# A gated mixture of experts feeding a recurrence: eight chunks of plain fp32 products in place of four chunks of split ones

**Trace summary.** The page is one execution under the profiler, slowest core; times in us unless marked ns, Lnnn a source line. Parts: engine busy times, 40 slices in busy tenths (PEclk is TensorE's granted clock), DMA queues, the critical chain, the costliest instruction groups (busy, mean ns, idle before and its releaser), DMA issues.

```text
span 226.9 us, 7474 instructions; the slowest of 8 cores (225.0 to 226.9 us)
## 1 busy us (share of the span) xinstructions
PE 222.0 (98%) x3050; PEld 196.5 (87%) x3050; DVE 104.5 (46%) x446; ACT 105.1 (46%) x636; POOL 1.6 (1%) x11
## 2 busy tenths in 40 slices
PE   7999998999999999999999999999999999999996
PEld 6899887898888888888888888888888888888885
DVE  1388661267777454545554555454542222222221
ACT  3346510277777444455554455555543333333331
POOL 2000000000000000000000000000000000000000
PEclk9996999999999999999999999999999999999999
DMA  4997036000000000520000001000000010000010
GB/s 118 294 268 264 1 105 269 3 4 0 3 3 0 6 3 0 129 108 3 1 3 4 0 3 51 0 3 3 0 6 3 3 46 3 3 0 3 4 35 14
DMA packets 5126, 10.04 MB, mean 44 GB/s; under 512 B 818, under 2 KB 2276, under 8 KB 4708
## 3 DMA queue, kind: packets, MB, share of 16 engines
q1 hardware_dynamic: 4948, 9.47, 12.9%
q10 hardware_dynamic: 144, 0.09, 0.1%
HBM read 8.48 MB, written 1.07 MB: 42 GB/s over the span
## 4 chain that ended last, share of the span: by engine, by line
PE 97%; DVE 1%; issue 0%; ACT 0%; POOL 0%; DVEq 0%; POOLq 0%
PE up L432 40%; PE rec L432 33%; PE acc L432 22%; PE spare L432 2%; DVE x L1015 0%; DVE gate_parts L943 0%; DVE gate_parts L940 0%; DVE hs_first L988 0%; DVE x L1050 0%; POOL ones L835 0%; ACT spare L797 0%; PE rec L459 0%; ACT state_parts L791 0%; POOL probe L834 0%; DVEq L987 0%
## 5 line engine op out<-in xcount | busy, mean ns | idle before, releaser
L1055 DVE TENSOR_TENSOR state_parts<-spare,state_parts 128x8 f16<-128x8 f32 x255 | 42.5, 167 | 99.8 <-ACT spare L797 99.8
L797 ACT ACTIVATE spare<-rec 128x8 f32<-128x8 f32 x256 | 41.5, 162 | 91.7 <-PE rec L432 91.7
L432 PE MATMUL rec<-state_parts,wh_hi 128*128 128x8 f16 (+1 forms) x1036 | 65.4, 169 | 0.2 <-ACT spare L797 0.2
L432 PE MATMUL rec<-state_parts,wh_lo 128*128 128x4 f16 x1020 | 64.5, 168 | 0.0
L432 PEld LDWEIGHTS rec<-state_parts,wh_lo 128*128 128x128 f16 x1020 | 42.1, 96 | 20.4
L791 ACT ACTIVATE state_parts<-rec 128x8 f16<-128x8 f32 x255 | 44.1, 173 | 11.5 <-PE rec L432 11.5
L432 PE MATMUL up<-ones 128*128 128x256 f32 x233 | 47.2, 307 | 0.0
L432 PEld LDWEIGHTS rec<-state_parts,wh_hi 128*128 128x128 f16 x1036 | 42.8, 96 | 0.4 <-issue 0.4
L432 PEld LDWEIGHTS up<-ones 128*128 128x128 f32 x233 | 32.7, 188 | 0.0
L432 PE MATMUL up<-x_hi,w_hi 128*128 128x256 f32 x124 | 31.9, 317 | 0.6 <-DVE hs_first L988 0.6
L432 PE MATMUL up<-x_lo,w_hi 128*128 128x256 f32 x124 | 30.1, 302 | 0.0
(11 more groups left out here) (94 smaller groups left out, 181.4 us busy)
## 6 DMA issues: line engine op xcount, KB each, us to landing
w_raw<-w_in SPq DMA_DIRECT2D x14, 256.0 KB, 8.7
gate_bc<-scratch SPq DMA_DIRECT2D x3, 1024.0 KB, 6.1
x<-x_in SPq DMA_DIRECT2D x4, 256.0 KB, 7.5
out<-x SPq DMA_DIRECT2D x6, 128.0 KB, 2.0
w_raw<-w_in SPq DMA_DIRECT2D x2, 128.0 KB, 3.7
small<-s_in SPq DMA_DIRECT2D x1, 256.0 KB, 10.0
out<-x SPq DMA_DIRECT2D x2, 96.0 KB, 1.9
small<-s_in ACTq DMA_DIRECT2D x1, 92.0 KB, 3.6
```

Source lines behind the costliest of these rows:

```text
L432: return pe.matmul(dst, w, v, start=start, stop=stop, skip_group_check=True)
L797: act.activation(state(t), z(t), ACT.Tanh, scale=1.0 / Z_SCALE).then_inc(h_done, 1)
L1055: dve.tensor_tensor(low_part(t), state(t), high_part(t), ALU.subtract).then_inc(h_lo_done, 1)
```

**Old kernel.**

| what | value |
|---|---|
| three timed runs | 229.69, 233.32, 233.47 us (median 233.32) |
| span of the profiled execution, slowest core | 226.9 us (cores 225.0 to 226.9) |
| TensorE busy | 222.0 us (98%) |
| VectorE, ScalarE busy | 104.5 us, 105.1 us (46% each) |
| share of the chain that ended last | TensorE 97% |
| granted TensorE clock, mean of each core | 0.992 to 1.000 |
| first state of the recurrence to last | 41.7 to 223.0 us |

**Computes.**

```python
x = x + moe(x, cond)        # per token: 256 -> shared 512 (silu gate) + 2 of 8 experts of 128 (gelu) -> 256
x = x + rnn(x, cond)        # 256 steps along time

# moe
shared = (silu(x @ sw1.T) * (x @ sw3.T)) @ sw2.T
s = sigmoid(x @ router_w.T + cond @ router_t_w.T)
_, idx = top_k(s + router_bias, 2)
combine = gates of the two, s / sum(s), zero for the other six
routed = sum_e combine[:, e] * (gelu(x @ rw1[e].T) @ rw2[e].T)
moe = (shared + routed) / 3

# rnn: h0 = cond
xW = x @ Wx + b
h[t] = tanh(h[t-1] @ Wh + xW[t])
```

**Change tried.** Eight chunks of 32 steps (128 tokens) instead of four of 64. All splits of x, weights, hidden activations and x1 are gone: each large product of every chunk is one plain fp32 matmul of 128 columns. The table gives a step four "passes", where a large product counts two and a bias product one, in an order that the new `plan` makes from a model of when the other engines are done. Fillers of ones come only once all D blocks are placed, as many as budget is left. Chunk 0's 128 tokens are routed alone (group A), the other seven tiles as group B, whose gates are turned at step 1 of the recurrence. The weights are loaded in another order, x in two transfers, and a chunk is stored in one transfer. The recurrence itself, `weights_low`, `weights_high`, the two tanhs and the subtraction, stays as it is.

```diff
-STEPS = 64
+STEPS = 32
-UNIT_MMS = 6
+UNIT_MMS = KT
-RATE, INPUT_RATE = 3, 2
-MORE_STEPS = 8
+HEAD, PASSES, BACKLOG, DVE_LAG = 4, 4, 4, 2
+EXTRA = {14: 2, 24: 2}
...
+    for t in range(-1, TIME - 1):
+        budget = HEAD if t < 0 else PASSES + EXTRA.get(t, 0)
+        while budget > 0:
+            if inputs and inputs[0][0] <= t:
+                _, c, n = inputs.pop(0)
+                assert t <= c * STEPS - 3, (c, t)
+                pe[t].append((c, "I", n))
+                budget -= 1 if n < BIAS_MMS else 2
+                continue
...
+            c, unit, n = current.pop(0)
+            pe[t].append((c, unit, n))
+            budget -= 2
...
+        idle[t] = budget // 2 if next_d[0] == CHUNKS else 0
...
 FIRST_PE = (
-    "T0 T1 time_bias logits0 T2 T3 T4 T5 logits1 logits2 logits3 D0 T6 T7 D1 T8 D2 T9 T10 D3 T11 T12 "
-    "turn_gates0 turn_gates1 T13 spread0 T14 spread1 T15 spread2 spread3 D4 D5 D6 D7 start D8 D9 D10 D11 inputs"
+    "T0 T1 time_bias logits0 T2 T3 T4 D0 T5 T6 D1 T7 D2 D3 logits1 T8 T9 turn_gates T10 spread0 spread1 T11 D4 T12 "
+    "D5 T13 D6 T14 D7 T15 D8 start D9 D10 D11 inputs"
 ).split()
...
+            def up_mm(c, i, k):
...
+                ins = mm(up_bank(c, i), w_raw[:, col:col + P], x[:, c, k, :], k == 0, k == KT - 1)
...
+            def down_mm(c, b, m):
...
+                ins = mm(acc[:, m, :], w_raw[:, col:col + P], hs[b][:, :], b == 0 and m == 0, b == BLOCKS - 1)
...
             for t in range(TIME - 1):
                 weights_low(t)
                 weights_high(t)
-                for c in range(1, CHUNKS):
-                    moe(c, t)
-                for _ in range(IDLE_STEPS.count(t)):
-                    mm(up[0][:, 0:TOK], ones[:, 0:P], ones[:, :], True)
+                moe(t)
+                if t == TURN_STEP:
+                    turn_later_gates()
+                for _ in range(IDLE[t]):
+                    mm(up[0][:, 0:2 * P], ones[:, 0:P], ones[:, :], True)
```

More of the change, by code:

```diff
@@ L42 @@
 S_COLS = WH + KT * DIM
[L45 to L50, removed]
+ALL_TILES = CHUNKS
+LATER_TILES = ALL_TILES - 1
+LOGIT_OPS, ROUTE_OPS = 1, 21
+ROUTED = (ROUTE_OPS + 2, ROUTE_OPS + 1)
 UP_BANKS = 3
-UNITS = ("T0 T1 T2 T3 T4 T5 D0 T6 T7 D1 T8 D2 T9 D3 T10 T11 D4 T12 D5 T13 D6 T14 D7 T15 "
-         "D8 D9 D10 D11").split()
+UNITS = ("T0 T1 T2 T3 T4 D0 T5 T6 D1 T7 T8 D2 T9 D3 T10 D4 T11 D5 T12 D6 T13 D7 T14 D8 T15 "
+         "D9 D10 D11").split()
 UNIT_COLS = KT * P
-UNIT_MMS = 6
-CHUNK_MMS = len(UNITS) * UNIT_MMS
-LOADS = [u.split() for u in ("T0", "T1", "T2 T3", "T4 T5", "T6 T7", "D0 D1", "T8 T9", "D2 D3", "T10 T11", "T12 T13",
-                             "T14 T15", "D4 D5", "D6 D7", "D8 D9", "D10 D11")]
+UNIT_MMS = KT
+LOADS = [u.split() for u in ("T0", "T1", "T2 T3", "T4 T5", "D0 T6", "T7 D1", "D2 D3", "T8 T9", "T10 T11", "D4 T12",
+                             "D5 T13", "T14 D6", "T15 D7", "D8 D9", "D10 D11")]
 PLACES = [u for piece in LOADS for u in piece]
@@ L72 @@
 PIECES = list(zip(_ends, _ends[1:])) + [(WX, W_COLS)]
-X_AFTER = 4
+X_AFTER, WX_AFTER, WH_AFTER = 7, 12, 13
 def place(unit):
     return PLACES.index(unit) * UNIT_COLS
[L81 to L86, removed]
 GROUP = 16
@@ L95 @@
 BIAS_MMS = KT
-INPUT_MMS = BIAS_MMS * 3 * KT
-INPUT_LAG = 3
-AHEAD, BEHIND = 2, 4
+INPUT_MMS = BIAS_MMS + KT * KT
+INPUT_LAG = 2
 WARM_UPS = 10
+HEAD, PASSES, BACKLOG, DVE_LAG = 4, 4, 4, 2
+EXTRA = {14: 2, 24: 2}
 def plan():
[L109 to L126, removed]
@@ L172 @@
[L172 to L190, removed]
+    pe = {t: [] for t in range(-1, TIME - 1)}
@@ new lines, in plan, with free_from @@
+    act, dve, idle = {}, {}, {}
+    made, squashed, halved, multiplied, added = {}, {}, {}, {}, {0: -4}
+    next_t, next_d, current = [1, 0], [1, 0], []
+    next_squash, next_half, next_product = [1, 0], [1, 0], [1, 0]
+    inputs, last = [], {}
+    def free_from(c, tile):
+        if c == 0:
+            return -4
+        if tile >= 2 * SHARED:
+            return squashed.get((c, tile - SHARED), TIME) + 1
+        return (multiplied if tile % 2 else halved).get((c, tile // 2), TIME) + DVE_LAG
@@ new lines, in on @@
+    def on(place, size):
+        place[1] += 1
+        if place[1] == size:
+            place[0], place[1] = place[0] + 1, 0
+    for t in range(-1, TIME - 1):
[7 more added lines that the diff above has]
+                continue
+            if budget < 2:
+                break
+            if not current:
+                (ct, tile), (cd, b) = next_t, next_d
+                can_t = ct < CHUNKS and free_from(*divmod(ct * TILES + tile - UP_BANKS, TILES)) <= t
+                waiting = [i for i in range(b, BLOCKS) if multiplied.get((cd, i), TIME) + DVE_LAG <= t]
+                can_d = cd < CHUNKS and bool(waiting) and (b > 0 or added.get(cd - 1, TIME) + DVE_LAG <= t)
+                if can_d and (len(waiting) >= BACKLOG or not can_t or ct > cd):
+                    current = [(cd, f"D{b}", n) for n in range(UNIT_MMS)]
+                    on(next_d, BLOCKS)
+                elif can_t:
+                    current = [(ct, f"T{tile}", n) for n in range(UNIT_MMS)]
+                    on(next_t, TILES)
+                else:
+                    break
+            c, unit, n = current.pop(0)
+            pe[t].append((c, unit, n))
+            budget -= 2
+            if n == UNIT_MMS - 1:
+                if unit[0] == "T":
+                    made[c, int(unit[1:])] = t
+                elif unit == f"D{BLOCKS - 1}":
+                    last[c] = t
+                    inputs += [(t + INPUT_LAG, c, i) for i in range(INPUT_MMS)]
+        idle[t] = budget // 2 if next_d[0] == CHUNKS else 0
+        c, b = next_squash
+        if made.get((c, 2 * b if b < SHARED else b + SHARED), TIME) < t:
+            act.setdefault(t, []).append(("squash", c, b))
+            squashed[c, b] = t
+            on(next_squash, BLOCKS)
+        for c, at in last.items():
+            if at == t - 1:
+                dve[t] = [("residual", c, k) for k in range(KT)]
+                added[c] = t
+        room = 2 - len(dve.get(t, ())) - (t % GROUP == ADD_SLOT)
+        c, b = next_product
+        value = made.get((c, 2 * b + 1), TIME) if b < SHARED else t - 1
+        ready = halved.get((c, b), TIME) < t if b < SHARED else squashed.get((c, b), TIME) <= t
+        if room > 0 and ready and value < t:
+            dve.setdefault(t, []).append(("product", c, b))
+            multiplied[c, b] = t
+            on(next_product, BLOCKS)
+            room -= 1
+        c, b = next_half
+        if room > 0 and squashed.get((c, b), TIME) <= t:
+            dve.setdefault(t, []).append(("half", c, b))
+            halved[c, b] = t
+            on(next_half, SHARED)
@@ L193 @@
+    assert not inputs and next_d[0] == CHUNKS
+    return pe, act, dve, idle
+PE_WORK, ACT_WORK, DVE_WORK, IDLE = plan()
+TURN_STEP = 1
 FIRST_PE = (
-    "T0 T1 time_bias logits0 T2 T3 T4 T5 logits1 logits2 logits3 D0 T6 T7 D1 T8 D2 T9 T10 D3 T11 T12 "
-    "turn_gates0 turn_gates1 T13 spread0 T14 spread1 T15 spread2 spread3 D4 D5 D6 D7 start D8 D9 D10 D11 inputs"
+    "T0 T1 time_bias logits0 T2 T3 T4 D0 T5 T6 D1 T7 D2 D3 logits1 T8 T9 turn_gates T10 spread0 spread1 T11 D4 T12 "
+    "D5 T13 D6 T14 D7 T15 D8 start D9 D10 D11 inputs"
@@ L258, in moe_rnn @@
         b_parts = sb("b_parts", [P, DIM], F32R)
-        ones = sb("ones", [P, TOK], F32R)
+        ones = sb("ones", [P, 2 * P], F32R)
         t_bias = sb("t_bias", [P, EXPERTS])
         comb_t = sb("comb_t", [LATER_TILES * EXPERTS, P])
-        per_token = {n: sb(n, [P, CHUNKS * TOK // P, EXPERTS])
+        per_token = {n: sb(n, [P, ALL_TILES, EXPERTS])
                      for n in ("logit", "score", "sel", "hit", "first", "mask", "comb")}
-        per_tile = {n: sb(n, [P, CHUNKS * TOK // P]) for n in ("top", "den", "inv", "half")}
-        gate_twice = sb("gate_twice", [P, TOK // P, LOW_ROW + EXPERTS])
+        per_tile = {n: sb(n, [P, ALL_TILES]) for n in ("top", "den", "inv", "half")}
+        gate_twice = sb("gate_twice", [P, LOW_ROW + EXPERTS])
         gate_parts = sb("gate_parts", [LOW_ROW + EXPERTS, TOK], F32R)
@@ L279, in moe_rnn @@
         acc = pb("acc", [P, KT, TOK])
[L280 to L287, removed]
+        logit_bank, bias_bank = spare[1], rec[1]
+        first_gates, later_gates = spare[0], rec[1]
+        h = [bank_[:, 0:KT * GROUP * SEQS].rearrange("p (m n) -> p m n", m=KT) for bank_ in (spare[1], spare[0])]
+        spread = [bank_[:, n * TOK:(n + 1) * TOK] for bank_ in (rec[1], spare[0]) for n in range(EXPERTS // 2)]
         probe_set = sem("probe_set")
@@ L292, in moe_rnn @@
         b_loaded = sem("b_loaded")
-        x_loaded = [sem(f"x_loaded{c}") for c in range(CHUNKS)]
+        x_loaded = [sem(f"x_loaded{i}") for i in range(2)]
         w_loaded = [sem(f"w_loaded{i}") for i in range(len(PIECES))]
@@ L312, in moe_rnn @@
         score_done = sem("score_done")
-        router_step = sem("router_step")
```

(213 more changed lines are left out.)

262 lines of the change are left out of this document (53 added, 209 removed), and 11 rows, old and new, of the table FIRST_DVE.

**Effect.** Change in run time: +4.1%.

| what | before | after |
|---|---|---|
| median of the timed runs (range) | 231.5 us (229.18 to 233.47, 4 runs) | 239.16 us (236.96 to 239.97, 4 runs) |
| ratio, 95% interval | | 1.041 (1.028 to 1.053) |
| span of the profiled execution, slowest core | 226.9 us | 235.2 us (its time: 236.96 us) |
| spans of the eight cores | 225.0 to 226.9 us | 226.7 to 235.2 us |
| granted TensorE clock, mean of each core | 0.992 to 1.000 | 0.888 to 0.921 |

The kernel is 4% slower. Two of the four runs of the kernel before (233.32 and 233.47 us) fell in a slower state of the chip, and the ratio leaves them out, so it is not 239.16 over 231.5.

A forecast was written before the change was run, and what follows sets the result against it. The prediction took the step-by-step recurrence to bound the kernel, with TensorE setting full steps: 12 us saved, 14 lost and 0.5 for the later gates' turn, 2 us over 229.7, so 232 us, 221 to 239 in 8 of 10 cases.

The forecast's parts named there:

- half a microsecond for the later gates: In the recurrence: 0.5 us added for the later gates' turn.
- let these steps stay at 0.71: End of the recurrence: the last 40 steps were to stay at 0.71 us each.
- The term of the full steps: Recurrence: about 213 steps with two plain fp32 products take 0.77 us against 0.71, 14 us lost.
- The record's own pace: Chunk 0: a plain fp32 record of 128 columns should take some 0.115 us.
- That TensorE sets such a step: Full recurrence steps: TensorE, not the loop, sets the step, at 0.77 us against 0.71.
- The term ahead of the recurrence: Ahead of the recurrence: halved chunk 0 without splits puts the first state at 30 us, 12 us saved.
- the floor it named: Chunk 0: the weights' transfers end near 22.5 us; last input products and first state still take 2.3 us.
- The other side it named: Recurrence: four records fit the gap, steps stay at 0.71 to 0.72, end 219 us; faster by over 2%: 0.30.

**Why the prediction was wrong.**

It said 232 us, within 2% of before with a 45% chance, and a range up to 239. It came out 4% slower, at 239.16 us. The sum had two main terms, 12 us saved ahead of the recurrence (chunk 0 halved and without splits) and 14 us lost in it (dearer steps), half a microsecond for the later gates, and no term for TensorE's clock. That the total came out only just above the range is luck: a loss in the steps that was put some 9 us too high covered most of the 13 us that the clock and the stall took.

**The main cause is TensorE's clock, lost twice in the recurrence.** In the profiled runs the slowest core grew by 8.3 us: the first state came 9.7 us earlier (32.0 after 41.7), the recurrence took 17.4 us more (198.7 for 181.3 us), and the stores behind it 0.6 us more. Of the 17.4 us, 12.8 are gone in a kernel with two mends, a third matmul of ones (a filler) in the steps that hold no product and chunk 1's gates first used at step 15 instead of step 8, whose recurrence takes 185.9 us on its slowest core. They are:

- *The tail, 4.4 us.* Some 40 steps have no product left and get two matmuls of ones where they had three. The clock falls to 0.50 and a step takes 0.85 instead of 0.71 us. The prediction let these steps stay at 0.71. With a third filler put back alone the kernel went from 1.041 to 1.022 of the time before; with one taken from the kernel before, that one became 3.9% slower. So the cause is shown in both directions. The 4.4 us are the recurrence with only the gates mended (190.3 us, and no core loses its clock there before the tail) less the 185.9.
- *The gates' stall and the half clock behind it, 8.4 us on the slowest core* (12.8 less 4.4). Chunk 1's gates are first used at step 8 and landed at 42.7 us (the chain of turn, store and broadcast load had started at 34.6); VectorE waited 3.0 us with the next state's subtraction behind it, TensorE 2.5, and the clock was at 0.50 until about 56 us, with steps of 1.25 us instead of 0.73. With the first use of the gates moved to step 15 alone the ratio fell from 1.041 to 1.012. The wait itself is the smaller part: on the four cores that kept the clock behind it the recurrence took 191.2 to 191.8 us, 0.9 to 1.5 more than the 190.3 without the stall; on the four that lost it, 193.8 to 198.7, or 3.5 to 8.4 more. The prediction gave the gates 0.5 us, for their turn on TensorE, and had no wait in it.

With both mended the kernel takes 226.81 us, 0.989 of the time before (0.983 to 0.996). So the change's own trade, fewer products and a shorter chunk 0 for dearer steps, is a small gain; its schedule turned it into a loss of 4%. On this trade the prediction's two terms did as follows.

**The term of the full steps was three times too large.** It priced a step with two plain products of 128 columns, four matmul records, like one with four split matmuls of 256 columns (0.77 us), and put 213 steps at 0.065 us over the old 0.71: 14 us. Its own rows give 0.06 for that difference, so 13. The step took 0.73 us. With clean clocks the recurrence grew by 4.6 us (185.9 against 181.3), or 213 steps at 0.022 us. The record's own pace was as forecast: twelve in 1.58 us at the end of chunk 0, 0.116 us each without the last one's latency. The term is the small difference of two steps, so little moves it much: from the first large matmul to the next step the old four took 0.56 us (43.71 to 44.27), the new four 0.53 us (120.23 to 120.76). That TensorE sets such a step was right: at full clock a step with only fillers takes 0.71, one with two products 0.73.

**The term ahead of the recurrence, 12 us, was 9.7 us on the slowest core** of the profiled run, and 6.3 us on that of the kernel with both mends (first state at 35.4). The forecast was 30 us, and a core whose clock stays high (0.97 from 20 to 30 us) has its first state at 30.4. But the floor it named, the end of the weights' transfers at 22.5 us, was not what set this: in the changed kernel, with the mends or without, no core's TensorE waits for a transfer after 17 us, and on the core that was quickest there the chain runs through TensorE without a gap from 13.7 to 28.8 us. Cores whose clock in that stretch is 0.87, 0.77, 0.69 and 0.58 have their first state at 32.0, 31.7, 33.5 and 35.4 us, over several runs. So the miss goes with the clock again. What lowers it in chunk 0 stays open: seven wide matmuls of ones among the narrow logits of the later tokens did not hold it and cost 1.6%, and the clock also falls, in both kernels, on cores that have no wait for a transfer ahead of the fall.

**The other side it named**, steps at 0.71 to 0.72 and an end at 219 us, did not come either: at full clock the steps took 0.73, and the best kernel that was run 226.81 us.

On the clock, the Trainium skill, "TensorE: Matmul & The Clock Gate", section "HAM oscillation — how this bites in real kernels", tells of a matmul kernel in which each wait for data lets the clock drop and the work behind it starts slow. The trace here agrees on four of eight cores, the slowest among them: 1.00 up to 40 us, TensorE waiting 2.5 us for VectorE's work behind a transfer, and 0.50 afterwards. The section puts the drop down to idle time of the engine; in the tail the records show TensorE busy for 2.00 us of every 2.00, and the clock falls all the same. For this kernel the measurement decides: small matmuls and two fillers, though they leave no idle record, don't hold the clock, and three do.

**What to carry to other kernels.**

In a kernel bound by a latency loop, matmuls of ones are part of the design: when a rewrite changes how much work a step holds, keep the fillers at least where they were and read the granted clock of the steps that have no real work. When stages ahead of a loop get shorter, look for what used to hide behind them; here a transfer path of 8 us (turn, store, broadcast load) landed too late for its first use, and a wait of 3 us in a queue that also carries the loop cost the slowest core nearly three times that, with the half clock behind it. Cores that lie far apart though they do the same work point to the clock, and the window of each core's clock shows where.

**What the runs showed of the hardware that had not been expected.**

- TensorE's granted clock fell to 0.50 in stretches in which its records show it 100% busy: with 8 small matmuls (4 or 8 columns) and 2 of 256 columns per step it was lost, with 3 of 256 columns kept at 1.00, in two different kernels.
- The fall comes late: in the kernel before with two fillers the last product ends at 172 us, the steps stay at 0.71 us, and the clock drops near 178 us, with no idle record between.
- Behind the gates' stall the clock fell on four of eight cores, those whose TensorE had waited longest (1.9 to 2.5 us, the others 1.0 to 1.6), and stayed low for up to 14 us, though TensorE was busy throughout with two plain products a step; then it came back under the same work. The length of the wait doesn't decide alone: in the kernel with three fillers, which keeps the stall, two of the cores that lost the clock had waited 1.4 and 1.5 us, and another that had waited 1.4 kept it.
- The clock also falls with no wait ahead of it: in chunk 0 of the kernel before (seen in its run with two fillers, which leaves chunk 0 as it was) one core went to 0.50 behind 24 narrow matmul records (8 columns) with TensorE busy in 2.00 of every 2.00 us, while another core with the same work stayed at 1.00.
- A step with two plain fp32 products of 128 columns took 0.73 us at full clock and 1.25 us at half clock, though the small matmuls, the two activations and the subtraction in it hardly changed: half clock costs such a step 0.52 us.
